# Four probability tiles in one transpose, on a ring of eight tiles

## The edit

The transposes of a head become four of four tiles (TURN = 4, TURNS = 4) in place of eight of two, with `probs` a ring of eight tiles in place of six. Row maxima keep their two tiles. VectorE takes two maxima and then one transpose, of the group of four tiles before; the last transpose of a head stands behind the first two maxima of the next head. The very last group is transposed in two halves with one signal. The waits on `pT_ready` of ScalarE and TensorE count groups of four.

```diff
@@ -34,6 +34,8 @@
 EPS = 1e-5
 SCALE = float(HP) ** -0.5
 NP = NQ // 2
+TURN = 4
+TURNS = NQ // TURN
 ZW = 2 * S - NI
 ZB0 = S - NI + 2
 
@@ -94,7 +96,7 @@
         stage_c = sb("stage_c", [128, 2, B * S], F16)
         stage_k = sb("stage_k", [128, 2, S], F16)
         stage_z = sb("stage_z", [128, 2, 3, ZW], F16)
-        probs = sb("probs", [128, 6, S])
+        probs = sb("probs", [128, 2 * TURN, S])
         negmax = sb("negmax", [128, 8])
         rowsum = sb("rowsum", [128, H * NQ])
         pT = sb("pT", [128, 2, NQ, S])
@@ -623,9 +625,10 @@
 
                 if q % 2 == 0:
                     act.wait_ge(max_ready, h * NP + (q // 2 + 1))
-                    if not (isinstance(h, int) and h * NQ + q < 6):
-                        act.wait_ge(pT_ready, slot_before(h, q // 2))
-                nc.scalar.activation(probs[:, q % 6, :], score_pair(q // 2)[:, q % 2, :], ACT.Exp,
+                if q % TURN == 0 and not (isinstance(h, int) and h * NQ + q < 2 * TURN):
+
+                    act.wait_ge(pT_ready, h * TURNS + (q // TURN - 1))
+                nc.scalar.activation(probs[:, q % (2 * TURN), :], score_pair(q // 2)[:, q % 2, :], ACT.Exp,
                                      bias=negmax[:, q % 8:q % 8 + 1],
                                      accum_out=rowsum[:, bass.ds(h * NQ + q, 1)]).then_inc(probs_ready, 1)
 
@@ -886,24 +889,35 @@
                 nc.vector.tensor_reduce(negmax[:, 2 * n % 8:2 * n % 8 + 2], score_pair(n)[:, :, :], AX.X,
                                         ALU.max, negate=True).then_inc(max_ready, 1)
 
-            def turn(h, par, n):
-
-                dve.wait_ge(probs_ready, h * NQ + (2 * n + 2))
-                if n == 0 and isinstance(h, int) and h == 1:
+            def turn(h, par, m):
+
+                tiles = slice(TURN * m, TURN * (m + 1))
+                slots = slice(TURN * (m % 2), TURN * (m % 2 + 1))
+                dve.wait_ge(probs_ready, h * NQ + tiles.stop)
+                if m == 0 and isinstance(h, int) and h == 1:
                     dve.wait_ge(v_rep_in, 16 * 16)
-                if n == 0 and not (isinstance(h, int) and h < 2):
+                if m == 0 and not (isinstance(h, int) and h < 2):
                     dve.wait_ge(av_ready, h - 1)
-                nc.vector.transpose(pT[:, par, 2 * n:2 * n + 2, :].rearrange("p a s -> p (a s)"),
-                                    probs[:, 2 * n % 6:2 * n % 6 + 2, :].rearrange("p a s -> p (a s)"))\
-                    .then_inc(pT_ready, 1)
+                nc.vector.transpose(pT[:, par, tiles, :].rearrange("p a s -> p (a s)"),
+                                    probs[:, slots, :].rearrange("p a s -> p (a s)")).then_inc(pT_ready, 1)
+
+            def turn_last(h, par):
+
+                for q in (NQ - 4, NQ - 2):
+                    dve.wait_ge(probs_ready, h * NQ + q + 2)
+                    s = q % (2 * TURN)
+                    ins = nc.vector.transpose(pT[:, par, q:q + 2, :].rearrange("p a s -> p (a s)"),
+                                              probs[:, s:s + 2, :].rearrange("p a s -> p (a s)"))
+                ins.then_inc(pT_ready, 1)
 
             def head(h, par, first=False):
-                for n in range(NP):
-                    row_max(h, n)
-                    if n >= 1:
-                        turn(h, par, n - 1)
+                for m in range(TURNS):
+                    row_max(h, 2 * m)
+                    row_max(h, 2 * m + 1)
+                    if m >= 1:
+                        turn(h, par, m - 1)
                     elif not first:
-                        turn(h - 1, 1 - par, NP - 1)
+                        turn(h - 1, 1 - par, TURNS - 1)
 
             head(0, 0, True)
             head(1, 1)
@@ -912,7 +926,7 @@
             with dve.Fori(0, (H - 4) // 2) as it:
                 for k in range(2):
                     head(it * 2 + (4 + k), k)
-            turn(H - 1, 1, NP - 1)
+            turn_last(H - 1, 1)
 
 
             dve.wait_ge(av_ready, H - 1)
@@ -1125,7 +1139,7 @@
             def values(h, par, kb, q0=0, q1=NQ):
 
                 if kb == 0:
-                    pe.wait_ge(pT_ready, h * NP + q1 // 2)
+                    pe.wait_ge(pT_ready, h * TURNS + q1 // TURN)
                     pe.wait_ge(v_diag_ready, (h + 1) * 4)
                     if not (isinstance(h, int) and h < 2):
                         pe.wait_ge(o_ready, h - 1)
```

## What the kernel has to compute

```python
content_score = einsum('bhsp,bhtp->bhst', q + u, k)
pos_score = _relative_shift(einsum('bhsp,htp->bhst', q + v, pos))
score = (content_score + pos_score) / sqrt(8)
weights = softmax(score, axis=-1)
out = einsum('bhst,bhtp->bhsp', weights, val)
```

## Where the time went without the edit

| | |
|---|---|
| time, median of 3 runs | 461.84 us (460.36 to 462.55) |
| the profiled execution: its time, its span | 462.41 us, 460.6 us |
| busy: PE, DVE, ACT, POOL | 346.2, 396.7, 262.2, 115.7 us |
| DVE busy in the stretch 200 to 250 us | 50.00 us of 50 |
| granted TensorE clock at 110 to 160 us, at 200 to 400 us | 0.83, 1.00 of full speed |
| DVE transposes (line 896) | 128, 158.7 us, mean 1240 ns |
| DVE row maxima (line 886) | 128, 153.7 us, mean 1200 ns |
| DVE idle ahead of the last transpose, which starts at 399.75 us | 0.46 us |

### Profiler output for the unedited kernel

One profiled execution on the slowest core, in us unless ns is written; L12 is line 12 of the kernel. 1 busy time (PEld: TensorE's weight loads), 2 busy tenths in 40 slices (PEclk: granted clock), 3 DMA queues, 4 the chain that ended last, 5 costly groups with the idle time before them and its releaser, 6 DMA issues.

```text
span 460.6 us, 17086 instructions
## 1 busy us (share of the span) xinstructions
PE 346.2 (75%) x6846; PEld 276.5 (60%) x6846; DVE 396.7 (86%) x569; ACT 262.2 (57%) x646; POOL 115.7 (25%) x158
## 2 busy tenths in 40 slices
PE   0877887063398987988988988889889889667784
PEld 0546664051176776766776767767667767663564
DVE  4979887146399999999999999999999999939685
ACT  1575544022566666666666666666666666613981
POOL 6574754200242012022021020120220210024652
PEclk9989988678589999999999999999999999977998
DMA  7004247899532132132231320321322301400002
GB/s 211 0 2 152 78 145 248 272 171 178 94 67 75 27 81 72 34 84 56 43 78 39 64 74 17 91 65 26 83 59 40 83 9 31 65 19 1 1 23 70
DMA packets 68627, 34.88 MB, mean 76 GB/s; under 512 B 37136, under 2 KB 67376, under 8 KB 68464
## 3 DMA queue, kind: packets, MB, share of 16 engines
q1 hardware_dynamic: 67824, 33.42, 30.4%
q10 hardware_dynamic: 576, 0.80, 0.7%
q0 software_dynamic: 192, 0.18, 0.2%
HBM read 19.17 MB, written 11.01 MB: 66 GB/s over the span
## 4 chain that ended last, share of the span: by engine, by line
DVE 57%; issue 17%; SPq 7%; ACT 6%; PE 5%; DMA 3%; POOL 3%; DVEq 1%; POOLq 0%; ACTq 0%
DVE pT L896 28%; DVE negmax L886 17%; SPq L353 4%; DVE xh L705 3%; DMA v_rep<-pT 2%; ACT v_rep L601 2%; ACT v_rep L589 1%; DVE stat L695 1%; PE pair L1169 1%; DMA x<-in_x 1%; PE pair L971 1%; DVE sqsum L814 1%; DVE x L828 1%; POOL grs L465 1%; DVE v_rep L820 1%
## 5 line engine op out<-in xcount | busy, mean ns | idle before, releaser
L628 ACT ACTIVATE probs<-pair,negmax 128x512 f32<-128x512 f32 x256 | 173.9, 684 | 116.7 <-DVE negmax L886 116.6
L896 DVE STREAM_TRANSPOSE pT<-probs 128x1024 f32<-128x1024 f32 x128 | 158.7, 1240 | 12.4 <-ACT probs L628 12.4
L886 DVE TENSOR_REDUCE negmax<-pair 128x2 f32<-128x1024 f32 x128 | 153.7, 1200 | 16.3 <-PE pair L1119 16.1
L1102 PE MATMUL pair<-stage_k,stage_c 128*32 128x512 f16 x1024 | 117.4, 408 | 67.0 <-ACT probs L628 51.2
L1108 PE MATMUL pair<-stage_z,stage_q 128*32 128x512 f16 x1024 | 111.9, 386 | 0.0
L1102 PEld LDWEIGHTS pair<-stage_k,stage_c 128*32 128x32 f16 x1024 | 50.6, 140 | 89.7 <-ACT probs L628 66.9
L1119 PE MATMUL pair<-stage_z,stage_q 128*32 128x222 f16 (+57 forms) x1024 | 103.3, 282 | 0.0
L511 POOL COPY v_diag<-v_rep 32x512 f32 (+1 forms) x60 | 36.6, 610 | 250.3 <-PE pair L1134 208.1
L1114 PE MATMUL pair<-stage_z,stage_q 128*32 128x16 f16 (+56 forms) x1024 | 98.7, 278 | 0.0
L1134 PE MATMUL pair<-pT,v_diag 128*32 128x128 f32 (+1 forms) x2176 | 92.6, 269 | 3.6 <-DVE pT L896 3.6
L1134 PEld LDWEIGHTS pair<-pT,v_diag 128*32 128x32 f32 x2176 | 72.6, 112 | 4.0 <-DVE pT L896 3.8
(11 more groups left out here) (108 smaller groups left out, 303.6 us busy)
## 6 DMA issues: line engine op xcount, KB each, us to landing
v_rep<-pT SPq DMA_DIRECT2D x16, 256.0 KB, 7.4
stage_z<-z_scratch SPq DMA_DIRECT2D x16, 254.0 KB
qs_scratch<-pT SPq DMA_DIRECT2D x12, 256.0 KB, 2.7
stage_q<-qs_scratch SPq DMA_DIRECT2D x126, 24.0 KB
stage_z<-z_scratch SPq DMA_DIRECT2D x16, 128.0 KB
qc_scratch<-pT SPq DMA_DIRECT2D x8, 256.0 KB, 3.0
kc_scratch<-pT SPq DMA_DIRECT2D x8, 256.0 KB, 3.2
stage_k<-kc_scratch SPq DMA_DIRECT2D x16, 128.0 KB
```

The costliest lines, as they stand in the source:

```text
L628: nc.scalar.activation(probs[:, q % 6, :], score_pair(q // 2)[:, q % 2, :], ACT.Exp, bias=negmax[:, q % 8:q % 8 + 1], accum_out=rowsum[:, ...
L886: nc.vector.tensor_reduce(negmax[:, 2 * n % 8:2 * n % 8 + 2], score_pair(n)[:, :, :], AX.X, ALU.max, negate=True).then_inc(max_ready, 1)
L896: nc.vector.transpose(pT[:, par, 2 * n:2 * n + 2, :].rearrange("p a s -> p (a s)"), probs[:, 2 * n % 6:2 * n % 6 + 2, :].rearrange("p a s ...
L1102: mm(bank[32 * j:32 * j + 32, :], all_rows[:, 32 * j:32 * j + 32], stage_k[:, par, :], start=True, stop=False, skip_group_check=True)
```

## Timing with the edit

New time over old: 1.0082, so slower.

The changed kernel takes 465.5 us (median of 12 runs, 463.64 to 467.74) against 461.7 us (460.28 to 464.41). The ratio is 1.0082, 95% interval 1.0062 to 1.0102: slower by 0.8%, where 460.4 us had been forecast. The profiled execution took 465.12 us with a span of 463.3 us, 2.7 us more than the one before.

A forecast was written before the change was run, and what follows sets the result against it. The prediction took VectorE to bound the kernel from the second head to the sixteenth: 461.8 - 4.9 (merging) - 0.5 (end) + 4.0 (stalls for pair 3) = 460.4 us, range 456.0 to 464.5.

The forecast's parts named there:

- the gain at 5.4: Heads 2 to 16 and the end: merging saves 4.9 us, filling the final wait with a transpose 0.5 us more.
- VectorE alone sets the pace of heads 2 to 16: Second to sixteenth head: VectorE runs without gap, a head takes eight times 2.26 us; TensorE and ScalarE wait for it.
- the late transpose makes TensorE late with pair 3: Next head's start: last transpose ends at 4.53 us, not 2.35; TensorE has pair 3 at 5.81, VectorE wants it at 5.54.
- this wait is 0.27 us in each of fifteen heads, 4.0 us: VectorE stalls for pair 3 at 0.27 us a head, 4.0 us; strongest way to slower: 0.67 us a head, 10 us.
- 0.1 us for two such signals together: Behind the late transpose: allowance for two signals, 0.1 us, in the time until pair 3 is ready at 5.81 us.
- 1.18 had been put: TensorE behind the late transpose: first product with the values 0.26 us, then a tile of scores 0.92 us from standstill.
- a merged transpose gains 0.08 us, 4.9 us in all: VectorE, four merges in each of fifteen heads: each saves 1.15 - 1.07 = 0.08 us, an estimate; 4.9 us in all.
- 0.46 us of idleness ahead of the last transpose would go: At the end: the 0.46 us wait for the last exponentials is filled with a transpose, saving 0.5 us.

## Looking back

### Why the forecast of 460.4 us was wrong

The change made the kernel slower because the wait that it added in heads 2 to 16, 6.4 us, is larger than what it gained there, 4.1 us. The forecast had the wait at 4.0 us and the gain at 5.4, and left out a loss of 1.8 us at the start.

- **That VectorE alone sets the pace of heads 2 to 16, and that nothing else is in the way before: right.** In the kernel before it was busy 100.00 us of 100 from 200 to 300 us; in the changed one 98.44.
- **That the late transpose makes TensorE late with pair 3: right, and it is the main cause of the slower kernel.** The last transpose of a head now runs behind two maxima of the next head and covers four tiles, so it ends 4.53 us from the head's start. TensorE, in order, stands for it ahead of the first product with the values, and the scores that complete a head's pair 3 (its tiles 6 and 7), which VectorE wants next, come behind that product. With only those scores put ahead of the product the changed kernel took 459.48 us, ratio 0.994 to the kernel before, where the change as made has 1.0082; with only the transpose put back between the two maxima it took 458.11 us, ratio 0.9897. With those scores put ahead in the kernel before, nothing changed (ratio 0.9999).
- **That this wait is 0.27 us in each of fifteen heads, 4.0 us: too small.** This is the first step that failed. Heads 2 to 16 take 271.50 us, and 265.09 us without the wait: 6.4 us, 0.43 a head. In ten heads inside the engines' loop it is about 0.33 us: TensorE started 0.23 us after the transpose ended (243.69 to 243.92), where the forecast, without a row for it, had 0.1 us for two such signals together; the product and the tile of scores behind it took 1.08 us, where 1.18 had been put. In the three heads written out ahead of the loop and behind it TensorE started after 0.05 us (389.84 to 389.89) and the loss is 0.19 us. In the two other heads TensorE's granted clock fell after it had stood for the transpose (0.57 of full speed from 170 to 174 us, 0.72 from 316 to 322 us), and VectorE waited 1.10 us, and 0.54 and 0.39 us. These two heads lost about 2.2 us together, where 0.5 had been put; why the clock fell in these two and not in the others stays open.
- **That a merged transpose gains 0.08 us, 4.9 us in all: too large.** A transpose of four tiles did take the 2.22 us to the next start that had been put (1.15 + 1.07; 241.40 to 243.61), but the two maxima ahead of it took 2.24 us (239.16 to 241.40) and not 2 x 1.11. A round of four tiles went from 4.51 to 4.46 us, so each of the 60 merges gained 0.05 to 0.06 us, up to 3.6 us in all. The forecast's own figures were loose as well: the maxima of 1,024 and of 512 elements that it compared, 1,200 and 655 ns, give 1.09 us for 1,024 more elements and not 1.07, and 60 times 0.08 us is 4.8. With the same order and ring but the transposes unmerged the kernel took 469.21 us, 3.7 us more than the changed one; part of that may be waiting, as VectorE waited for scores 8.2 us there against 6.5. The Trainium skill (Perfetto Trace Analysis, "Optimizing Scalar/DVE Operations") puts the cost of one VectorE instruction on SBUF beside its elements at about 60 ns and says that larger operations can improve throughput where the engine is saturated; the 0.05 to 0.06 us of a round agree with the figure.
- **What the forecast left out: the start.** While the first head ends, VectorE has no backlog, and its order decides what it can fill a gap with. Groups of four made it stand 1.34 and 0.57 us where pairs had work, and left a pair more to do: 14.51 us in place of 12.75 from the arrival of the values, 1.76 us lost. With only the last transpose put back between the two maxima it was 13.82 us.
- **That 0.46 us of idleness ahead of the last transpose would go: right. What came behind it was luck.** The profiled execution gained another 1.95 us there, which the forecast did not have: the 32 transposes of the reciprocals took 3.84 us at a granted clock of 1.00, where they took 5.69 us at 0.66. The three kernels with two maxima ahead of a head's last transpose all showed 3.84 us there, the three others 5.47 to 5.69. In the changed kernel the clock was low just before, 0.58 from 405.69 to 409.80 us, in products that VectorE's reciprocal and copies cover; why it falls at another moment was not tried.
- **The sum, from the profiled executions:** -4.1 (merging and the end's idleness) + 6.4 (the wait for pair 3) + 1.8 (the start) - 1.95 (behind the attention) + 0.6 (ahead of it, not the change's) = +2.7 us, of 460.6. The medians differ by 3.8 us; runs of the changed kernel spread over 4 us, and which heads lose clock in each was not traced.

### What to carry to other kernels

Larger instructions on the engine that sets the pace gain little each (0.05 us of 4.5 here), but they hand over their results later and in larger lots; go through every in-order engine that waits for those results and ask what stands behind its wait. If the pacing engine itself needs something from there, either move that work ahead of the wait (one number here, worth 6 us) or hand over the lot that is waited for earlier. An added wait of TensorE can also cost more than its length: behind two of fifteen here the granted clock fell to half.

### What the runs showed of the hardware

- TensorE stood 1.46 to 1.86 us in each of fifteen heads of the changed kernel and went on at full clock behind thirteen of them; behind two the granted clock fell to half, in one almost at once and in the other some 0.7 us after TensorE had started again. Groups of four 512-column matmuls then started 0.43 us apart in place of 0.21. With about 0.96 us of standing in most heads, the kernel with the scores moved ahead showed 1.00 from 160 to 396 us throughout.
- From the end of a transpose to TensorE's first matmul behind it 0.05 us passed in heads written out (149.86 + 2.30 to 152.21, 387.55 + 2.29 to 389.89), but 0.23 us in the heads inside the loop (241.40 + 2.29 to 243.92). Whether the loop's computed wait is the reason was not tried.
- A VectorE instruction's price beside its elements depends on its neighbour: with the transposes unmerged a second one of two tiles starts 1.12 us after the first, and a maximum 1.15 us after the second.
